# A vision tower on one core: order of GpSimd's and ScalarE's work at both ends of the expert stage

## What was changed

On GpSimd the low parts of an expert step stand behind the first sum instead of behind the second sum and the roots. The roots of norms 30 and 31 are taken in one chain on blocks twice as wide. ScalarE empties q and k of soft chunk 0 at the head of the last expert step. In the soft stage the high and low part of norm 47 move from step 2 to step 3, and its turn from step 3 to step 5.

```diff
--- before.py
+++ after.py
@@ -114,6 +114,16 @@
 def turns_at(t):
 
     return norms_at(t - 2)
+
+
+def soft_halves_at(i):
+
+    return [3 * CHUNKS - 1] if i == 3 else scales_at(2 * CHUNKS) if i == 0 else []
+
+
+def soft_turns_at(i):
+
+    return [3 * CHUNKS - 1] if i == 5 else turns_at(i + 2 * CHUNKS) if i < 2 else []
 
 
 def routed(t):
@@ -379,7 +389,7 @@
 
         st = sb("st", [P, 4, CT, 6])
         mv = sb("mv", [P, 4, CT, 2])
-        rstd = sb("rstd", [P, 7, CT])
+        rstd = sb("rstd", [P, 10, CT])
         xn = sb("xn", [P, CT, 4, 2, D])
         xcat = sb("xcat", [P, 4, CT, 2 * D], F16)
         zero4 = sb("zero4", [P, CT])
@@ -689,6 +699,41 @@
                     ln(nc.gpsimd.tensor_tensor(shift[:, u, :], zero4[:, :], rstd[:, 6, :], ALU.subtract))
                 assert k[0] == LN_STEPS[stage]
 
+            def roots_of_pair(n):
+
+                u, base, k = n % 4, ln_base(n), [0]
+                wide = [P, 2, CT]
+                first, inner, tmp = rstd[:, 4:6, :], rstd[:, 6:8, :], rstd[:, 8:10, :]
+                eps2, var, mean = bc(ln_eps[:, :].unsqueeze(1), wide), mv[:, u:u + 2, :, 1], mv[:, u:u + 2, :, 0]
+
+                def ln(ins):
+                    k[0] += 1
+                    ins.then_inc(ln_step, 1 if k[0] < LN_STEPS[1] else LN_STEPS[1] + 1)
+
+                def ln_wait():
+                    pool.wait_ge(ln_step, base + k[0])
+
+                pool.wait_ge(ln_aggr, n + 2)
+                pool.wait_ge(n_scaled, n - 2)
+                ln(nc.gpsimd.tensor_tensor(tmp, var, eps2, ALU.add))
+                ln_wait()
+                ln(inverse_root(first, tmp))
+                ln_wait()
+                ln(nc.gpsimd.tensor_tensor(inner, first, var, ALU.mult))
+                ln_wait()
+                ln(nc.gpsimd.tensor_tensor(tmp, inner, first, ALU.mult))
+                ln_wait()
+                ln(nc.gpsimd.tensor_tensor(inner, tmp, eps2, ALU.add))
+                ln_wait()
+                ln(inverse_root(tmp, inner))
+                ln_wait()
+                ln(nc.gpsimd.tensor_tensor(rstd[:, u:u + 2, :], tmp, first, ALU.mult))
+                ln_wait()
+                ln(nc.gpsimd.tensor_tensor(inner, mean, rstd[:, u:u + 2, :], ALU.mult))
+                ln_wait()
+                ln(nc.gpsimd.tensor_tensor(shift[:, u:u + 2, :], bc(zero4[:, :].unsqueeze(1), wide), inner, ALU.subtract))
+                assert k[0] == LN_STEPS[1]
+
             def low_part(n):
                 pool.wait_ge(n_hi, n + 1)
                 nc.gpsimd.tensor_tensor(xcat[:, n % 4, :, D:2 * D], xn[:, :, n % 4, 0, :], xcat[:, n % 4, :, 0:D],
@@ -731,12 +776,17 @@
                                         ).then_inc(hx_added, 1)
 
             def moe_body(ck):
+                t = ck.c + CHUNKS
                 expert_sum(ck, 1)
+                for n in scales_at(t):
+                    low_part(n)
                 expert_sum(ck, 2)
-                for n in norms_at(ck.c + CHUNKS):
-                    roots_of(n)
-                for n in scales_at(ck.c + CHUNKS):
-                    low_part(n)
+                if len(norms_at(t)) == 2:
+                    roots_of_pair(norms_at(t)[0])
+                else:
+                    for n in norms_at(t):
+                        roots_of(n)
+                for n in scales_at(t):
                     if n >= 2 * CHUNKS:
                         add_x(n)
                 expert_sum(ck, 3)
@@ -754,7 +804,7 @@
                 normalise(ck)
                 for n in norms_at(ck.c + 2 * CHUNKS):
                     roots_of(n)
-                for n in scales_at(ck.c + 2 * CHUNKS):
+                for n in soft_halves_at(ck.c):
                     low_part(n)
                     add_x(n)
 
@@ -921,6 +971,8 @@
             def moe_body(ck):
                 t = ck.c + CHUNKS
                 router_tanh(t - 1)
+                if not has(ck, 1):
+                    soft_qk(Chunk(0, 0, 0, False))
                 for e in range(E):
                     if has(ck, 1):
                         if e == 0 and has(ck, -1):
@@ -938,11 +990,6 @@
                                 scale(n)
                             high_part(n)
 
-            for e in range(4, E):
-                gelu(Chunk(0, 0, 0, False), e)
-            all_chunks(act, moe_body, 4)
-
-
             def soft_qk(ck):
 
                 for k, (name, col) in enumerate((("q", "Q"), ("k", "K"))):
@@ -952,6 +999,11 @@
                     nc.scalar.activation(qk[:, ck.u, k, :], bank_of(ck, "soft", name)[:, 0:256], ACT.Identity,
                                          bias=bqk[:, k:k + 1], scale=scale_of(wscale, col)).then_inc(act_emptied, 1)
 
+            for e in range(4, E):
+                gelu(Chunk(0, 0, 0, False), e)
+            all_chunks(act, moe_body, 4)
+
+
             def soft_exp(ck):
                 ring.wait_emptied(act, ck, "soft", "s")
                 if ck.c >= 2:
@@ -968,13 +1020,11 @@
                 act.wait_ge(ring_full, ring.filled(ck, "soft", "o"))
                 copy(aoT[:, ck.c, :], bank_of(ck, "soft", "o")[:, 0:256]).then_inc(act_emptied, 1)
 
-            soft_qk(Chunk(0, 0, 0, False))
             soft_qk(Chunk(1, 1, 1, False))
             soft_exp(Chunk(0, 0, 0, False))
             for i in range(CHUNKS + 1):
-                if i < CHUNKS:
-                    for n in turns_at(i + 2 * CHUNKS):
-                        x16_out(n, bank[6])
+                for n in soft_turns_at(i):
+                    x16_out(n, bank[6])
                 if 0 <= i - 1:
                     soft_pt(Chunk(i - 1, (i - 1) % 2, i - 1, False))
                 if i + 2 < CHUNKS:
@@ -983,9 +1033,8 @@
                     soft_o(Chunk(i - 1, (i - 1) % 2, i - 1, False))
                 if 0 <= i + 1 < CHUNKS:
                     soft_exp(Chunk(i + 1, (i + 1) % 2, i + 1, False))
-                if 0 <= i < CHUNKS:
-                    for n in scales_at(i + 2 * CHUNKS):
-                        high_part(n)
+                for n in soft_halves_at(i):
+                    high_part(n)
 
 
             def apply_bn(c):
@@ -1984,9 +2033,8 @@
                 last.then_inc(ring_full, 1)
 
             for i in range(CHUNKS + 1):
-                if i < CHUNKS:
-                    for n in turns_at(i + 2 * CHUNKS):
-                        turn16(n, bank[6])
+                for n in soft_turns_at(i):
+                    turn16(n, bank[6])
                 if 0 <= i + 1 < CHUNKS:
                     soft_scores(Chunk(i + 1, (i + 1) % 2, i + 1, False))
                 if i + 2 < CHUNKS:
```

## The program it belongs to

```python
h = tokens(x)                                    # 128 images, 64 tokens of 64 features each
h = h + sigmoid_attention(layernorm(h))
h = h + topk_experts(layernorm(h))               # inside: a second layernorm, 8 experts, top 2
h = h + softmax_attention_bn(layernorm(h))       # adds its own normalised input too
h = h + dense_experts(layernorm(h))              # 8 experts, softmax gate

# topk_experts
for e in range(8):
    y = y + (gelu(xn @ W1[e] + b1[e]) @ W2[e] + b2[e]) * w_full[..., e, None]
# softmax_attention_bn
score = softmax((x @ Wq + bq) @ (x @ Wk + bk).T / 64)
y = relu(batchnorm((score @ (x @ Wv + bv)) @ Wl + bl)) + x
```

## The kernel as it stood

| | value |
|---|---|
| time of the profiled execution | 621.98 us |
| its span in the trace | 620.2 us |
| TensorE (PE) busy | 538.5 us, 87% |
| VectorE (DVE) busy | 383.8 us, 62% |
| ScalarE (ACT) busy | 370.2 us, 60% |
| GpSimd (POOL) busy | 286.8 us, 46% |

### One profiled run, no edit

The page is one execution under the profiler, slowest core; times in us unless marked ns, Lnnn a source line. Parts: engine busy times, 40 slices in busy tenths (PEclk is TensorE's granted clock), DMA queues, the critical chain, the costliest instruction groups (busy, mean ns, idle before and its releaser), DMA issues.

```text
span 620.2 us, 14468 instructions
## 1 busy us (share of the span) xinstructions
PE 538.5 (87%) x5359; PEld 305.7 (49%) x5359; DVE 383.8 (62%) x1100; ACT 370.2 (60%) x730; POOL 286.8 (46%) x500
## 2 busy tenths in 40 slices
PE   3978697988999998789989999778966788999996
PEld 1634484756777775234433434357844553333332
DVE  2375546376557764358788767756868844565655
ACT  2145436857888888667657767436855754445451
POOL 9252622343666666555665776643215863300000
PEclk9985556999999999979999999858985757999999
DMA  9963112000000040123342443000000000010101
GB/s 185 186 162 76 35 34 52 2 3 3 3 3 3 3 142 3 64 78 102 90 135 85 144 135 114 24 0 2 4 2 0 2 2 0 18 26 18 27 17 35
DMA packets 45719, 31.30 MB, mean 50 GB/s; under 512 B 34161, under 2 KB 35921, under 8 KB 45649
## 3 DMA queue, kind: packets, MB, share of 16 engines
q1 hardware_dynamic: 44592, 29.68, 18.2%
q0 software_dynamic: 1056, 0.68, 0.6%
HBM read 25.90 MB, written 4.46 MB: 49 GB/s over the span
## 4 chain that ended last, share of the span: by engine, by line
PE 68%; DVE 10%; ACT 8%; POOL 7%; issue 5%; SPq 1%; DMA 1%; DVEq 0%; POOLq 0%; ACTq 0%
PE bank L1582 62%; ACT arena L914 2%; POOL rstd L653 2%; PE bank L1700 2%; ACT xn L829 2%; POOL xcat L694 2%; ACT x16all L793 1%; PE bank L1720 1%; POOL late L725 1%; PE bank L2095 1%; DVE xn L1230 1%; DVE late L1376 1%; DMA x32all<-in_L_attn_Wo_dram 1%; DVE xn L1491 1%; PE bank L1970 1%
## 5 line engine op out<-in xcount | busy, mean ns | idle before, releaser
L1582 PE MATMUL bank<-x16all,whi 128*128 128x512 f16 (+1 forms) x320 | 110.7, 380 | 3.6 <-ACT arena L914 2.5
L1582 PE MATMUL bank<-x16all,wlo 128*128 128x512 f16 (+1 forms) x320 | 109.7, 375 | 0.0
L914 ACT ACTIVATE arena<-bank,b1c,wscale 128x512 f32<-128x512 f32 x128 | 90.5, 782 | 10.3 <-PE bank L1582 10.2
L694 POOL TENSOR_TENSOR xcat<-xn,xcat 128x256 f16<-128x256 f32 x64 | 43.2, 681 | 98.9 <-ACT xcat L793 98.8
L725 POOL TENSOR_TENSOR late<-late 128x512 f32<-128x512 f32 x48 | 60.9, 1269 | 58.7 <-DVE late L1376 58.7
L793 ACT ACTIVATE x16all<-bank 128x512 f16<-128x512 f16 (+1 forms) x64 | 38.5, 601 | 78.3 <-PE bank L1700 47.4
L1582 PE MATMUL bank<-arena,w 128*64 128x512 f32 x256 | 65.0, 621 | 4.8 <-DVE late L1376 4.7
L653 POOL TENSOR_TENSOR rstd<-rstd,minus_half 128x4 f32<-128x4 f32 x64 | 65.1, 1017 | 5.0
L1257 DVE COPY arena<-bank 128x512 f32<-128x512 f32 x80 | 52.7, 687 | 22.9 <-PE bank L1582 22.4
L1376 DVE SCALAR_TENSOR_TENSOR late<-bank,cols,stage 128x512 f32<-128x512 f32 x64 | 46.2, 737 | 24.6 <-issue 14.0
L1582 PEld LDWEIGHTS bank<-x16all,whi 128*128 128x128 f16 (+1 forms) x320 | 29.4, 103 | 64.6 <-ACT arena L914 23.2
(11 more groups left out here) (233 smaller groups left out, 1015.7 us busy)
## 6 DMA issues: line engine op xcount, KB each, us to landing
stage<-expert_weights SPq DMA_DIRECT2D x128, 128.0 KB, 3.0
stage<-in_x_dram SPq DMA_DIRECT2D x8, 576.0 KB, 7.3
tokens<-late SPq DMA_DIRECT2D x8, 256.0 KB, 2.4
h<-tokens SPq DMA_DIRECT2D x8, 256.0 KB, 3.3
out_dram<-h SPq DMA_DIRECT2D x16, 128.0 KB, 2.0
arena<-in_L_ffn_W_dram SPq DMA_DIRECT2D x2, 256.0 KB
x32all<-in_L_attn_Wo_dram SPq DMA_DIRECT2D x2, 128.0 KB, 5.8
w<-in_L_ffn_W_dram POOLq DMA_DIRECT2D x1, 256.0 KB, 8.6
```

What stands on the lines that cost most here:

```text
L694: nc.gpsimd.tensor_tensor(xcat[:, n % 4, :, D:2 * D], xn[:, :, n % 4, 0, :], xcat[:, n % 4, :, 0:D], ALU.subtract).then_inc(n_split, 1)
L914: nc.scalar.activation(gbuf[:, ck.u, e, :], bank_of(ck, "up", f"e{e}")[:, :], ACT.Gelu, bias=b1c[:, e:e + 1], scale=scale_of(wscale, "W1") ...
L1582: return mm(out, lhsT, rhs, start=start, stop=stop)
```

## Measured

Run time went down by 2.3%.

The changed kernel took 607.56 us (606.85 to 608.97), against 621.63 us for the kernel before on the same chip: a ratio of 0.9773, interval 0.9748 to 0.9798, 14.1 us less. Its profiled execution took 607.84 us, with a span of 606.1 us where the one before had 620.2 us.

What follows compares the result with a forecast made beforehand. The prediction held the expert stage bound at both ends by GpSimd's order of work, in between by TensorE and ScalarE. Terms 5 + 6 + 1.5 = 12.5 us off 621.7 gave 609.2 us, range 605.0 to 614.0.

Steps and rivals of the forecast that it cites:

- The start: Start of the expert stage: norm 29's low part runs ahead of the second sum and root chains; net 5 us less.
- the turn earlier by 5.5 us: Start of experts: TensorE's turn waits 5.57 us for norm 29's low part; moved, it starts when TensorE is free, near 259.9.
- 1 us of pace: Start of experts: TensorE comes out of the pause at a slower pace, so about 1 us more could return.
- 2 us of new wait: Start of experts: first chunk's third sum still stands behind the pair chain; its fold waits an estimated 2 us.
- The end: End of experts: early q and k and norm 45's earlier low part save 6 us net by the first soft turn.
- The regular steps: Regular chunks between start and end: TensorE did not wait for the low part, so they should keep their period.
- The soft stage: Soft stage: last turn, two steps later, waits for nothing, but its copies lengthen a regular step; 1.5 us less net.
- The way to slower: Every chunk: second sum late by about 0.67 us, some 11 us over 16, third sum delayed; 622.5 us; slower chance 0.02.

## Looking back

### Why the prediction was right, and where a step missed

**The main cause.** The kernel became 14.1 us faster (621.63 to 607.56 us, ratio 0.9773, 0.9748 to 0.9798) because TensorE's pauses at both ends of the expert stage shrank, and with them the stretches at half clock behind them: of the 14.1 us between the profiled spans 9.9 are idle time of TensorE, and 4.2 busy time. From the copy of turned norm 43 to that of norm 46, the end of the experts, the time fell from 29.24 to 21.20 us; from the copy of norm 27 to that of norm 30, the start, from 38.42 to 34.09 us. At the end the larger part is ScalarE's emptying of q and k at the head of the last expert step: with it put back alone, the end took 26.58 us, 5.4 more. With the low parts alone put back it took 24.26 us, 3.1 more. On the kernel before, the low parts alone brought the end to 26.03 us, and the pair's single chain and the early q and k without the low parts to 24.05 us. So q and k are worth 5.2 to 5.4 us of the 8.0, and the low parts 3.1 to 3.2. At the start it is the shorter root chain of two norms: with two chains put back alone, the start took 3.5 us more. Each of these figures is from one profiled execution. The medians of four show that all three parts count, but not their order: the changed kernel took 611.0 us with q and k late, 612.4 us with the low parts late and 612.5 us with two chains, and their intervals overlap.

**The start: 5 us predicted, 4.3 measured; right, with the reason it gave.** The prediction said that the low part would leave its place behind the roots, and that the third sum, still behind the pair's chain, would become the next wait, an estimated 2 us. TensorE's fold waited 2.26 us. Its terms do not quite give its 5, though: the turn earlier by 5.5 us, 1 us of pace and 2 us of new wait make 4.5. The single parts show why a gain can't be read off one wait: the low parts' place alone, on the kernel before, removed the 5.57 us wait and shortened the start by 0.7 us, since the fold then waited 4.87 us behind two root chains. The changed kernel with two chains again needed 37.59 us for the start, 3.5 more than with the pair. So the low part is worth little without the pair. The pair without the low parts took 34.07 us for the start in one kernel and 36.65 us in another that is the same up to there: behind the same pause of 2.93 us TensorE's granted clock was 1.00 in the one and 0.50 in the other. What the early low part adds to the pair at the start is about 1.0 us where the clock stays at 1.00 in both (34.07 against 33.1 us, below), and 2.6 us where it fell in both (36.65 against 34.09 us). The 0.7 us that are missing to 5 are within what the clock does: two kernels are the same as the changed one up to this point, one with q and k put back late and one with the last soft turn put back early, and both took 33.1 us for this stretch. Their clock was 1.00 from 268 to 272 us, where the changed kernel's was 0.57.

**The end: 6 us predicted, 8.0 measured; a term too small.** The mechanism held, with q and k ready before TensorE asks and with the fold of chunk 15 as the wait that is left (3.99 us). The prediction did not say how its 6 us are made up. What it named is the wait for q and k, the half pace behind it, and the low part of norm 45, whose turn waited 3.01 us. What it left out is the turn of norm 44 at the head of the last step. In the kernel before it also waited for a low part that stood behind a root. The two turns, that of norm 44 first:

```profile
397.74 0.38 PE L1700 MATMUL bank<-ident,xcat 128*128 128x128 f16 x4 [1.34 <-POOL xcat L694]
...
412.18 0.61 PE L1700 MATMUL bank<-ident,xcat 128*128 128x128 f16 x4 [3.01 <-POOL xcat L694]
```

From copy 43 to copy 44 the kernel before took 8.82 us, and the changed kernel 7.43. That is 1.4 of the 2.0 us that were missing. With the low parts alone put back it is 8.83 us again, and with q and k alone put back it stays at 7.43, so it is the low part's place that brings it. Why the prediction's size fell short by the other 0.6 us stays open. The larger part of the gain is q and k: up to the fold's pause TensorE stayed at full clock in the last step and ran its eight down projections in 1.94 us, where it took 3.68 us before. The stretch with these projections, in the kernel before and then in the kernel after (busy time of PE, PEld, DVE, ACT, POOL, then TensorE's granted clock, the DMA share and GB/s):

```profile
402.00:408.00 6.00, 6.00 (x43) 3.84 (x42) 2.30 (x12) 2.43 (x4) 0.00 (x0) 0.50 0.01 3
```

```profile
396.00:402.00 6.00, 4.12 (x56) 2.29 (x55) 5.79 (x20) 4.58 (x9) 4.04 (x5) 1.00 0.00 0
```

The granted clock was 0.50 before and 1.00 after. The Trainium skill, page "TensorE: Matmul & The Clock Gate", section "What's actually happening", names two clock levels, 1.2 and 2.4 GHz; these rows agree with it, as stretches without a change of level show 0.50 and 1.00.

**The regular steps: no change predicted, 0.9 us measured; this step failed.** The prediction said that TensorE did not wait for the low part there, and that these steps keep their period. TensorE did wait for it, by a little that the timeline does not mark as idle: before, the low part ended only 0.26 us ahead of the turn that needs it, and the turn started 0.08 us behind the end of the down projections, 2.02 us behind their start. With the low part early it follows after 1.87 us, without a gap, and the period is 8.70 us instead of 8.83 in seven of the thirteen steps. All five kernels with early low parts took 110.3 us for the thirteen steps, all three with late ones 111.2 us, so it is the low part's place that does it.

**The soft stage: 1.5 us predicted, 1.7 measured; right, in a stretch that scatters.** The prediction said that the turn of norm 47, moved two steps later, would wait for nothing. With that turn back in its early step alone, the stage took 42.59 us instead of 40.83, behind a pause of 2.37 us. In four kernels with the late turn the stage took 39.95 to 41.24 us, in four with the early one 41.61 to 43.54. That the turn helps is shown by this, but that 1.7 came so near to 1.5 is in part luck. The median of the kernel with the turn early (607.4 us) does not show the gain: in its profiled execution the start and the part behind the aggregate were 1.6 us shorter together, in code that is the same.

**The way to slower.** The prediction's strongest way to a slower kernel was a second sum that is late by a low part's 0.67 us in every step. In the kernel after GpSimd still idles 0.89 us ahead of that sum, waiting for VectorE, so the 0.67 us fit in the gap. The 622.5 us given for it do not follow from its price either: 16 times 0.67 us over 609.2 make 619.9, and the rest has no term.

**What the sum left out.** The four parts give 14.9 us by the two traces. Behind the batch norm's aggregate, where nothing was changed, the kernel after was 0.8 us shorter. Ahead of the experts its profiled execution was 1.6 us later, with the granted clock at 0.57 in the stretch 130 to 136 us where that of the kernel before has 1.00. The kernel before with only the low parts moved is the same up to there and was 1.5 us later too, at 0.60, so this is not the change's doing. All six kernels of the experiments were 1.2 to 2.3 us later there, at 0.52 to 0.74. Whether the kernel before often runs this stretch at full clock was not tried.

### What to carry to other kernels

Before a wait is counted as gain, ask what else stands behind the same work on the engine that releases it: here the next user of that engine inherited 4.87 of 5.57 us, until the work itself was made shorter. On an engine that runs in order, put what another engine waits for first, into a gap where the engine waits itself. And split a comparison of two traces by fixed events: in the steady steps a part of 0.9 us came out the same to 0.05 us in eight kernels, while single executions of one kernel scattered by up to five. Behind a pause of TensorE the stretches themselves scatter, by 1.0 and 2.6 us in code that is the same, so there one trace is not enough.

### What was not expected of the hardware

- Pauses of TensorE of about the same length end at either clock. After 2.93 us, identical code ran on at 1.00 or 0.50, and the start of the experts came out 2.6 us apart. After 2.26 us the changed kernel's eight down projections took 3.12 us, and after 2.24 us the same code, in the kernel with q and k late again, took 1.94 us. A pause of 4.88 us was followed by 0.50 (3.68 us).
- GpSimd's inverse root took 1.01 us on 128x4 and 1.64 us on 128x8, while its plain operations took 0.20 us on either. So two root chains of 4.0 us each became one of 5.4 us, and not of 4.0.
- VectorE's four scalings of a chunk (128x64 each) took 0.97 us with GpSimd idle in the soft stage. In the last regular steps, where GpSimd works beside them, they took 2.31 us before and 1.92 us after. The Trainium skill, page "SBUF — State Buffer", section "SBUF: two separate sides", says that GpSimd and some kinds of VectorE instructions share one pair of ports as an exclusive lock, which the one that starts first holds for its whole instruction. The rows agree in direction; no run here isolates it.
